# Shifted copies of x for unit 1: from TensorE into the layer-2 PSUM banks instead of through DRAM (CIN tower, 8 cores)

### Which function is being tuned?

```python
z   = einsum('bhd,bmd->bhmd', x0, prev)      # x0 = e; prev = e in layer 1, cur in layer 2
cur = relu(einsum('bpd,pn->bnd', z.reshape(b, h*m, d), W[0]))   # n = 128
result = concat([cur1, cur2], axis=1).sum(-1)                   # [b, 256]
h = relu(concat([result, dense_ctx]) @ W_top1 + b_top1)
h = relu(h @ W_top2 + b_top2)
y = h @ W_top3
```

### Which lines change?

For unit 1 alone (`TURNED = (1,)`) the trip through DRAM is left out, and a and the five b are made as in unit 0, but in full width and in the middle of layer 2 of unit 0. The six banks are now handed out by a list of slots, in which each turned operand takes a slot of its own between two steps.

- SyncE: the two stores and six loads of unit 1 go; the MLP's weights and unit 2's stores and loads move up in its list.
- TensorE: ahead of q = 1 `pick_unit` (four matmuls of 128 columns in fp32); ahead of q = 8, 9, 10, 12, 14, 16 `turn_unit` (one matmul of 512 columns in fp32r, for a and then b of c = 0, 1, 2, 3, LAST), each after a wait for its bank.
- ScalarE: ahead of q = 3 `unit_hi` (copy of 512 columns), ahead of q = 9 `copy_a` (copy of 512 columns from the bank to `a_rows`); `upper_z` moves to q = 12, 13, 15, 17, 18.
- VectorE: ahead of q = 6 `unit_lo` (32 partitions x 512); the products move to q = 10, 12, 13, 15, 17 and read b from PSUM.
- Layer 1 itself, the lower parts and everything from unit 1 on keep their places. Units 2 and 3 still go through DRAM.

```diff
+TURNED = (1,)
+LOADED = tuple(u for u in range(1, UNITS) if u not in TURNED)
+AT_PICK = {1: 1}
+AT_X_HI = {1: 3}
+AT_X_LO = {1: 6}
+AT_TURN = {1: {8: UNSHIFTED, 9: 0, 10: 1, 12: 2, 14: 3, 16: LAST}}
+AT_A_COPY = {1: 9}
+AT_TURNED_PRODUCT = {1: [10, 12, 13, 15, 17]}
+AT_TURNED_HI_Z = {1: [12, 13, 15, 17, 18]}
+def slots_in_order():
+    slots = []
+    for u in range(UNITS):
+        for q in range(STEPS):
+            if q in AT_TURN.get(u + 1, {}):
+                slots.append((u + 1, AT_TURN[u + 1][q]))
+            slots.append(u * STEPS + q)
+    return slots
+SLOTS = slots_in_order()
...
+        def y_bank(step):
+            return y_ps[SLOTS.index(step) % BANKS]
...
-                sp.wait_ge(xt_stored, 2 * 16 * u)
+                sp.wait_ge(xt_stored, 2 * 16 * (LOADED.index(u) + 1))
...
-            store_xt(1)
-            load_shifted(1)
+            if 1 in LOADED:
+                store_xt(1)
+                load_shifted(1)
...
+            def wait_bank(slot):
+                if slot < BANKS:
+                    return
+                before = SLOTS[slot - BANKS]
+                if isinstance(before, tuple):
+                    v, place = before
+                    if place == UNSHIFTED:
+                        pe.wait_ge(a_turn_copied, TURNED.index(v) + 1)
+                    else:
+                        pe.wait_ge(products, product_at(part_of(v), place))
+                elif OWNER[before] == "V":
+                    pe.wait_ge(macs, macs_to(before + 1))
+                else:
+                    pe.wait_ge(scaled_done, scaled_to(before + 1))
+            def pick_unit(v):
+                pe.wait_ge(gathered[part_of(v)], 16 * TILES)
+                pe.wait_ge(x_lo_done, FIRST_PARTS + TURNED.index(v))
+                if v >= 3:
+                    pe.wait_ge(z2_copied, v - 2)
+                for r in range(ROWS_PT):
+                    dst = with_step(turn_ps[:, r * COLS:r * COLS + 1], [[P, TILES], [1, COLS]])
+                    last = nc.tensor.matmul(dst, pick[:, r, :], rows[:, v, :].rearrange("p (k d) -> p k d", k=TILES),
+                                            start=(r == 0), stop=(r == ROWS_PT - 1))
+                last.then_inc(picked, 1)
+            def turn_unit(v, place):
+                slot = SLOTS.index((v, place))
+                wait_bank(slot)
+                pe.wait_ge(x_hi_done, FIRST_PARTS + TURNED.index(v) + 1)
+                pe.wait_ge(x_lo_done, FIRST_PARTS + TURNED.index(v) + 1)
+                nc.tensor.matmul(y_ps[slot % BANKS][:, :], turns[:, place, :], x_first[:, :], start=True,
+                                 stop=True).then_inc(a_turned if place == UNSHIFTED else b_turned, 1)
...
+                        pe.wait_ge(x_lo_done, FIRST_PARTS + sum(v <= u + 1 for v in TURNED))
...
+                    if look and u + 1 in TURNED:
+                        if q == AT_PICK[u + 1]:
+                            pick_unit(u + 1)
+                        if q in AT_TURN[u + 1]:
+                            turn_unit(u + 1, AT_TURN[u + 1][q])
...
-                    if step >= BANKS:
-
-                        before = step - BANKS + 1
-                        if OWNER[before - 1] == "V":
-                            pe.wait_ge(macs, macs_to(before))
-                        else:
-                            pe.wait_ge(scaled_done, scaled_to(before))
-                    bank = y_ps[step % BANKS]
+                    wait_bank(SLOTS.index(step))
+                    bank = y_bank(step)
...
+            def unit_hi(v):
+                act.wait_ge(picked, FIRST_PARTS + TURNED.index(v) + 1)
+                nc.scalar.copy(x_first[:, :], turn_ps[:, :]).then_inc(x_hi_done, 1)
+            def copy_a(v):
+                act.wait_ge(a_turned, TURNED.index(v) + 1)
+                act.wait_ge(products, part_of(v) * NC)
+                slot = SLOTS.index((v, UNSHIFTED))
+                nc.scalar.copy(a_rows[:, :], y_ps[slot % BANKS][:, :]).then_inc(a_turn_copied, 1)
...
+                    if u + 1 in TURNED and q == AT_X_HI[u + 1]:
+                        unit_hi(u + 1)
+                    if u + 1 in TURNED and q == AT_A_COPY[u + 1]:
+                        copy_a(u + 1)
...
+                elif u in TURNED:
+                    dve.wait_ge(a_turn_copied, TURNED.index(u) + 1)
+                    made = [place for place in AT_TURN[u].values() if place != UNSHIFTED]
+                    dve.wait_ge(b_turned, TURNED.index(u) * NC + made.index(c) + 1)
+                    if u > 1:
+                        dve.wait_ge(cur_done, part)
+                    b = y_ps[SLOTS.index((u, c)) % BANKS][:, :]
...
+            def unit_lo(v):
+                lower = slice(FIELDS, 2 * FIELDS)
+                dve.wait_ge(x_hi_done, FIRST_PARTS + TURNED.index(v) + 1)
+                nc.vector.tensor_tensor(x_first[lower, :], turn_ps[lower, :], x_first[lower, :].bitcast(f32),
+                                        ALU.subtract).then_inc(x_lo_done, 1)
...
+                    if u + 1 in TURNED and q == AT_X_LO[u + 1]:
+                        unit_lo(u + 1)
```

More of the change, by code:

```diff
@@ L263, in build_program @@
         z_first = with_step(scaled[:, 1, 0, 0, 0:1], [[W, NC], [1, W]])
-        free = [y_ps[(TAIL_STEP + n) % BANKS] for n in range(BANKS)]
+        def y_bank(step):
+            return y_ps[SLOTS.index(step) % BANKS]
+        free = [y_bank(TAIL_STEP + n) for n in range(BANKS)]
         BY = ("act", "dve")
@@ L343, in _ @@
             sp.dma_start(wt3_sb[:, :], wt3).then_inc(mlp_in, 16)
-            for u in range(2, UNITS):
-                store_xt(u)
-                load_shifted(u)
+            for u in LOADED:
+                if u > 1:
+                    store_xt(u)
+                    load_shifted(u)
             sp.wait_ge(row_copied, 1)
@@ L473, in tile_first @@
                 def tile_first(t):
-                    if u == 0:
+                    if u not in LOADED:
                         return t[:, c, cols]
@@ L892, in _ @@
                             dve.wait_ge(macs, macs_to(step) + r - ACCS + 1)
-                        nc.vector.scalar_tensor_tensor(acc, y_ps[step % BANKS][:, r * FEATS:(r + 1) * FEATS],
+                        nc.vector.scalar_tensor_tensor(acc, y_bank(step)[:, r * FEATS:(r + 1) * FEATS],
                                                        x[:, u, j * FIELDS + h:j * FIELDS + h + 1], acc,
```

12 lines of the change are left out of this document (7 added, 5 removed).

### What does the profiler show before the change?

One profiled execution on the slowest core, in us unless ns is written; L12 is line 12 of the kernel. 1 busy time (PEld: TensorE's weight loads), 2 busy tenths in 40 slices (PEclk: granted clock), 3 DMA queues, 4 the chain that ended last, 5 costly groups with the idle time before them and its releaser, 6 DMA issues.

```text
span 155.4 us, 2875 instructions; the slowest of 8 cores (152.2 to 155.4 us)
## 1 busy us (share of the span) xinstructions
PE 133.7 (86%) x587; PEld 108.8 (70%) x587; DVE 124.1 (80%) x322; ACT 96.2 (62%) x313; POOL 109.6 (71%) x76
## 2 busy tenths in 40 slices
PE   0699089965998299999999999499999999999894
PEld 0797068842775268867888888388888888788893
DVE  1087977517579999999999999999998899999210
ACT  3247138534576339884977987486988888882111
POOL 1788934736247986656889989969998998997000
PEclk9999959997589959999999999999999999999555
DMA  2966501434942122221002222000000000000000
GB/s 31 263 168 158 164 5 13 88 106 110 248 114 75 18 95 103 104 98 37 4 4 71 105 101 100 31 0 2 4 0 2 0 0 0 4 4 0 0 0 0
DMA packets 6866, 9.44 MB, mean 61 GB/s; under 512 B 1458, under 2 KB 3122, under 8 KB 6850
## 3 DMA queue, kind: packets, MB, share of 16 engines
q1 hardware_dynamic: 6338, 9.01, 19.2%
q0 software_dynamic: 512, 0.26, 2.0%
HBM read 8.87 MB, written 0.39 MB: 60 GB/s over the span
## 4 chain that ended last, share of the span: by engine, by line
PE 57%; DMA 13%; DVE 12%; issue 12%; SPq 2%; ACT 1%; DVEq 1%; ACTq 0%
PE y_ps L556 13%; PE y_ps L557 12%; PE y_ps L560 12%; DMA b_rows<-xt_dram 11%; DVE scaled L893 5%; PE y_ps L428 5%; DVE z_hi L754 4%; PE turn_ps L439 2%; PE y_ps L590 2%; DMA ident<-eye 2%; PE y_ps L456 2%; DVE scaled L745 1%; SPq L332 1%; PE cur_ps L491 1%; PE cur_ps L489 1%
## 5 line engine op out<-in xcount | busy, mean ns | idle before, releaser
L705 ACT ACTIVATE scaled<-y_ps,x 128x128 f32<-128x128 f32 x260 | 73.3, 380 | 8.0 <-PE y_ps L560 7.8
L893 DVE SCALAR_TENSOR_TENSOR scaled<-y_ps,x,scaled 128x128 f32<-128x128 f32 x252 | 69.4, 342 | 3.1 <-PE y_ps L560 1.6
L402 POOL TENSOR_TENSOR scaled<-scaled 128x1024 f32<-128x1024 f32 (+3 forms) x24 | 60.5, 2523 | 7.3 <-DVE scaled L893 3.1
L556 PE MATMUL y_ps<-f_hi,cur_hi 128*128 128x512 f32 x128 | 53.0, 414 | 5.7 <-DVE scaled L893 5.6
L557 PE MATMUL y_ps<-f_lo,cur_hi 128*128 128x512 f32 x128 | 51.6, 403 | 0.0
L560 PE MATMUL y_ps<-f_hi,cur_lo 128*128 128x512 f32 x128 | 51.5, 402 | 0.0
L556 PEld LDWEIGHTS y_ps<-f_hi,cur_hi 128*128 128x128 f32 x128 | 25.0, 195 | 13.8 <-issue 8.9
L560 PEld LDWEIGHTS y_ps<-f_hi,cur_lo 128*128 128x128 f32 x128 | 24.9, 195 | 5.6
L557 PEld LDWEIGHTS y_ps<-f_lo,cur_hi 128*128 128x128 f32 x128 | 25.0, 195 | 4.8
L745 DVE TENSOR_TENSOR z<-b_rows,a_rows 128x512 f32<-128x512 f32 x15 | 19.5, 1300 | 8.2 <-DMA b_rows<-xt_dram 8.2
L370 POOL TENSOR_TENSOR z_lo<-z,z_hi 128x512 fp32r<-128x512 f32 x9 | 12.8, 1430 | 11.9 <-ACT z_hi L613 11.9
(11 more groups left out here) (68 smaller groups left out, 110.1 us busy)
## 6 DMA issues: line engine op xcount, KB each, us to landing
b_rows<-xt_dram SPq DMA_DIRECT2D x15, 256.0 KB
f_raw<-f SPq DMA_DIRECT2D x8, 256.0 KB, 3.2
wt_sb<-wt SPq DMA_DIRECT2D x2, 512.0 KB, 7.0
a_rows<-xt_dram SPq DMA_DIRECT2D x3, 256.0 KB
w_sb<-w SPq DMA_DIRECT2D x1, 576.0 KB, 5.2
xt_dram<-rows SPq DMA_DIRECT2D x6, 64.0 KB
rows<-table,index POOLq DMA_INDIRECT x16, 3.9
ident<-eye SPq DMA_DIRECT2D x1, 64.0 KB, 3.4
```

The lines of the kernel that those rows point to most:

```text
L402: nc.gpsimd.tensor_tensor(t[:, :, 0:half, :], t[:, :, 0:half, :], t[:, :, n - half:n, :], ALU.add).then_inc(level_done, 1)
L556: nc.tensor.matmul(bank[:, :], hi, f1_hi[:, f1_block(c)], start=True, stop=False)
L705: mul = nc.scalar.mul(scaled_rows[:, first + r, :], y_ps[(u * STEPS + q) % BANKS][:, r * FEATS:(r + 1) * FEATS], x[:, u, j * FIELDS + h:j ...
L893: nc.vector.scalar_tensor_tensor(acc, y_ps[step % BANKS][:, r * FEATS:(r + 1) * FEATS], x[:, u, j * FIELDS + h:j * FIELDS + h + 1], acc, A ...
```

### How fast was the old version?

| | |
|---|---|
| Median of 3 runs (lowest to highest) | 156.72 us (156.53 to 157.22) |
| The profiled execution: its time | 157.36 us |
| its span, first to last instruction (core 3) | 155.4 us |
| spans of the eight cores | 152.2 to 155.4 us |
| TensorE busy, share of the span | 133.7 us, 86% |
| VectorE busy | 124.1 us, 80% |
| ScalarE busy | 96.2 us, 62% |
| GpSimd busy | 109.6 us, 71% |

### What was predicted before the run?

VectorE's waits for the DMA of `b_rows` in layer 2 of unit 0 were taken as the bound. Leads of 3.9, 6.15, then 5.7 us on core 3, 5.0 on core 6, cut 5.6 us: 151.1 us, range 149.0 to 154.4.

### Did it help?

Run time went down by 2.7%.

The median of ten runs of the changed kernel is 153.18 us (151.81 to 154.50), that of ten runs of the kernel before 157.77 us (156.53 to 161.07). The ratio is 0.9726, with a 95% interval of 0.9675 to 0.9777: 2.7% faster. On the 156.72 us of the forecast that is 152.4, against 151.1 forecast (ratio 0.964): inside the range, 1.3 us above the number. The profiled execution took 154.02 us. Comparisons leave runs out in which one die was disturbed.

The account below looks back on a forecast made before the run.

Parts of the forecast that it names:

- Leg 1: Unit 0 up to VectorE's start of step 9, core 3: at 33.8 instead of 37.66, a lead of 3.9 us.
- Leg 2: Unit 0, VectorE's start of step 9 to end of step 15: 7.5 us, ending at 41.3, lead 6.15 us.
- Leg 3: Step 15 to the end of unit 0: GpSimd's tree starts at 42.3 instead of 48.05; lead 5.7 us, which stays.
- z_lo gets there first: Rival, unit 0: VectorE's c = 3 goes ahead of GpSimd's tree, saving 1.3 us more: 149.8; chance 0.10.
- The clock: Rival: TensorE's clock falls in unit 0; one low stretch of 6.9 us costs 3.2, giving 154.3; chance 0.08.
- Wait for wait: Rival, unit 0: each of five products stalls TensorE, VectorE and ScalarE by 0.6, 3.0 us go: 154.1; chance 0.06.
- slower: Rival: TensorE stays at the low clock from step 0 to step 17, 20 us, giving 162; chance 0.04.
- At nothing: Parts counted as free: SyncE's dropped transfers, moved weights, unit 2's loads with 8 us of cover, `sum_columns` wait, `unit_hi`.
- The sum: Whole kernel: core 3 gains 5.7 us, core 6 5.0; 5.6 us less in the profiled execution, median 151.1.

Follow-up runs that it names:

- x2: Kernel before, trip through DRAM kept, with unit 1's products and upper parts placed as in the change: 157.38 us, ratio 0.9973.
- x5: Changed kernel with GpSimd's gathers of units 2 and 3 moved out of 23 to 36 us: 161.6 us, no ratio.
- x4: Changed kernel with GpSimd's first tree of unit 0 held until VectorE's lower part of c = 3 is done: 153.14 us, ratio 0.9715.
- x9: Kernel before with unit 2's gathers between GpSimd's splits and unit 3's behind the lower parts and first tree: 158.97 us, ratio 1.0010.
- x6: Changed kernel without the keep-warm matmuls behind the last step: 152.77 us, ratio 0.9689.

### Why was the prediction right, and where it missed?

*The bound.* It was the trip of `b_rows`, as the waits and the chain said: with the trip gone unit 0 is 6.0 us shorter, and with only the places changed nothing (x2).

*Leg 1*, forecast 11.8 us from step 0 to VectorE's step 9 on core 3 (33.8 - 21.97), measured 29.61 - 18.67 = 10.94. The pick, the turns and the wait for `unit_lo` were sized well (1.1, 0.46, 0.23 against 1.2, 0.46, 0.3). The missing 0.9 lies in the base: TensorE issued step 9 at 30.79 - 21.97 = 8.8 us before; now it is 28.65 - 18.67 = 9.98, less 1.8 for the three additions 8.2. Core 3 of before had itself lost 0.7 us ahead of step 4: its granted clock was 0.57 from 20 to 24 us. The forecast used 0.5 of it for core 6 and didn't take it out of the leg.

*Leg 2*, forecast 7.5 us, measured 37.00 - 29.61 = 7.39. Products from PSUM cost 0.65 to 0.68 each and waited for nothing. The Trainium skill ("SBUF — State Buffer", section "Who interferes with whom") says that a VectorE instruction with two inputs in SBUF contends with a GpSimd instruction that reads SBUF, and one with at most one, outside the two-port modes, does not. The traces agree: with `b_rows` in SBUF a product took 6.40 us beside a tree's addition and the lower part behind it (x5), and L848 4.26. Of core 3's fifteen full-width products the ten from `b_rows` took 0.67 to 3.75 us, the five from `y_ps` 0.65 to 0.68, though four of these five ran beside one of GpSimd's lower parts (33.05 to 34.32, 35.45 to 36.75, 36.96 to 38.26 us).

*Leg 3*, forecast: the tree starts 1.0 us behind step 15, L848 still takes 4 us, c = 3's matmul comes 25.5 us behind step 0. Measured: 38.22 - 37.00 = 1.2, 4.26, and 43.52 - 18.67 = 24.85. The rest of the unit took 7.9 us against 8.7, so that unit 0 was 32.8 instead of 34.2; this 0.8 is only TensorE's (see below). The rival "z_lo gets there first" didn't happen; x4 forced it, and it gave 1.1 of the 1.3 us that the rival promised, 0.4 of them only until unit 1.

*The other rivals.* The clock stayed at the higher level, 2.4 GHz, on core 3: granted 1.00 in each stretch of 8 us from 20 to 52. Cycling through banks did not bring it down there. Cores 5 and 7 had a low stretch, 36.2 to 39.6 and 36.4 to 39.8 us, behind their late banks, not ahead of them. Wait for wait didn't happen: the six turns waited 0.8 us in all (group L524). Nor did slower.

*At nothing.* Right for SyncE: no wait for `b_rows` in unit 1. x5 shows how near that was; with the loads issued 30.4 us behind step 0 in place of 19.7, unit 1 lost 10.

*What missed* is the step that from unit 1's first row every row is earlier by the same 5 to 6 us, up to the end and on every core. Up to the first row of unit 2 it held: from step 0 of unit 0 to there core 3 took 60.3 us in place of 66.7, that is 6.4 less, 5.7 of it forecast and 0.7 its own low clock of before; core 6 took 5.2 less, with 5.0 forecast; the mean core 5.5.

- The 0.43 us by which unit 1 is longer are no loss. From the end of LAST's lower part to the end of the product that meets the second tree VectorE takes 12.8 us on core 3 in both kernels. The first row is of before, the second of the change:

```profile
65.98 2.72 DVE L745 TENSOR_TENSOR z<-b_rows,a_rows 128x512 f32<-128x512 f32 x1
```

```profile
55.87 3.15 DVE L835 TENSOR_TENSOR z<-b_rows,a_rows 128x512 f32<-128x512 f32 x1
```

  What differs is where TensorE starts unit 1 in between. Before, its granted clock was 0.57 from 54 to 58 us and it came to unit 1 6.0 us behind LAST's part; now, at 1.00, 5.3 us behind. VectorE paces the stretch, so what unit 0 seems to gain by it unit 1 gives back. In x4 the product takes 3.5 to 3.6 us, and there 0.4 us are lost in fact.
- At the end, 1.03 us between the two profiled executions. It depends on when TensorE's clock falls. In the kernel before it fell 9 us behind the start of the last step on cores 0, 5 and 7, whose ends took 15.5 to 15.6, and 4.9 to 5.5 us behind on the others, with 16.7 to 17.2. In the change it fell 4.0 to 5.3 us behind on all eight, with 16.9 to 17.8. Not all of this is the change's: the two variants with the trip, x2 and x9, have mean ends of 17.13 and 16.83. x6 takes the whole cost away.
- 1.4 to 2.7 us in unit 0 on three cores, two of them the slowest. The sum followed cores 3 and 6 and had no term for it.

The spans of eight cores have a mean of 153.8 us over 29 executions of the kernel before and of 149.0 over 7 of the change, and the slowest of them lies 2.2 and 2.4 us above. So the change gained 4.8 us on the mean core and 4.3 by the ratio of the times, in place of 5.6. The mechanism was right in units 0 and 1. What the sum lacked were two terms that it set to zero: the end, 0.5 to 1.0 us, and the late cores, 0.8 on the mean core (33.57 against 32.75). That the number missed by less than both together is luck in part: on the five undisturbed cores the stretch to unit 2 fell from the 66.7 us of the mean core to 60.3, more than the 5.0 to 5.7 forecast, since core 3 of before had its own 0.7 us and cores 0 and 2 had lost more still.

### What carries over to other kernels?

If a wait for a DMA is the last to end in a stretch, other delays of the same stretch lie hidden under it: in x9, which keeps the trip, cores 2 and 6 were 1.5 us behind the fastest core at step 12 and 0.1 and 0.0 us at step 13, behind the wait. After it is gone they show on some cores, and a time that is the slowest core's then gains less than the undisturbed core does. Before such a loss is called the work of an engine that starts late, read the granted clock of the stretch, core by core. An operand that is brought straight into PSUM saves its trip and, as well, the contest that VectorE's two-input instructions have with GpSimd. Matmuls that are there to hold TensorE's clock belong where they lie beside a wait at the low level too; read the end of several cores before you keep them.
